# A vision tower's patch embedding, first expert stage and second attention with other operand shapes

## What was changed

Three parts of the kernel change, with the layouts of their inputs.

Embedding: the pixels are dealt to partitions so that the eight pixels of one partition have the same count. VectorE adds the squares of the upper four blocks to the lower four, then two to two, for both groups of the next pair at once; TensorE multiplies the two blocks left by one column of counts.

First experts: the rows of a tile are turned into a block of 128 features and one of 64, the latter copied twice (rows in memory are 64 columns longer for it). The weights become the stationary operand: six products with 128 rows and six with 64 rows, alternately on the lower and the upper half of the partitions, give the hidden tile turned. GELU runs in six instructions with a bias per partition, and its transposes and their copy fall away. The tile's expert weights are first copied to a fixed place, 768 columns by GpSimd and 384 by VectorE. The hidden and output tiles have two buffers.

Second attention: features are split 128 and 64 instead of 96 and 96; the 64-row products of queries, keys and values are placed on both halves where a partner exists. `outputs1(g - 2)` is issued ahead of `values1(g + 1)`.

The core of the diff:

```diff
+KA = 128
+KH = D - KA
+DX = D + KH
+ROW0 = DX + 2 * E0
...
+            def expert_weights0(t):
+                e = pool.value_load(etab0[t:t + 1, 0:1], min_val=0, max_val=E0 - 1)
+                if t >= 2:
+                    pool.wait_ge(s_hp, t - 1)
+                pool.tensor_copy(w1s[t % 2], w1_t[:, bass.ds(e * F0, F0)]).then_inc(s_w1s, 1)
+
+            pool.wait_ge(s_tab0, TAB0)
+            pool.wait_ge(s_w1, 16 * (E0 + 2))
+            expert_weights0(0)
+            expert_weights0(1)
             for t in range(NT):
+                if t + 2 < NT:
+                    expert_weights0(t + 2)
...
                     keys0(f)
                     values0(f)
+                if e + 1 < NP:
+                    squares(2 * e + 2)
                 if 0 <= r < NP:
                     router_turned0(r)
                 if 0 <= b < NP:
                     odds0(b)
                 if e + 1 < NP:
-                    squares(2 * e + 2)
+                    squares(2 * e + 3)
                 if 0 <= f < NP:
                     gate_exps0(f)
                     turned_picks0(f)
                 if 0 <= b < NP:
                     outputs0(b)
-                if e + 1 < NP:
-                    squares(2 * e + 3)
 
             use_tables(act, ACT.Gelu, 1)
             act.wait_ge(s_tab0, 1)
...
             def gelu(t):
                 act.wait_ge(s_hp, t + 1)
-                if t:
-                    act.wait_ge(s_hTp, t)
-                act.activation(hg[:, :].rearrange("p (b f) -> p b f", b=2), ps[:, 1:3, 0:F0 // 2], ACT.Gelu).then_inc(s_hg, 1)
+                act.wait_ge(s_b1c, t + 1)
+                if t >= 2:
+                    act.wait_ge(s_yp, t - 1)
+                for m in range(FB0):
+                    act.activation(hT0[t % 2][:, m, :], bank[1 + 2 * (t % 2) + m % 2][:, m // 2 * TS:(m // 2 + 1) * TS], ACT.Gelu,
+                                   bias=b1c[t % 2][:, m:m + 1]).then_inc(s_hg, 1)
...
             def queries1(p):
-                for n in range(3):
-                    act.wait_ge(s_qkp, 6 * p + n + 1)
+                for c, n in enumerate((0, 2, 1)):
...
+            def half_sums0(e):
+                n = 2 * e % XB
+                dve.wait_ge(s_xsq, 2 * e + 2)
+                dve.tensor_tensor(xsqs[0:KP, n:n + 2, 0:KB // 2 * R], xsqs[0:KP, n:n + 2, 0:KB // 2 * R],
+                                  xsqs[0:KP, n:n + 2, KB // 2 * R:KB * R], ALU.add).then_inc(s_fold, 1)
+
+            def quarter_sums0(e):
+                n = 2 * e % XB
+                dve.wait_ge(s_fold, 2 * e + 1)
+                dve.tensor_tensor(xsqs[0:KP, n:n + 2, 0:KB // 4 * R], xsqs[0:KP, n:n + 2, 0:KB // 4 * R],
+                                  xsqs[0:KP, n:n + 2, KB // 4 * R:KB // 2 * R], ALU.add).then_inc(s_fold, 1)
...
                     picked_rows0(f)
+                if e + 1 < NP:
+                    half_sums0(e + 1)
                 if e < NP:
                     embedded0(e)
+                if e + 1 < NP:
+                    quarter_sums0(e + 1)
...
-
-            def tile_hidden0(t):
-                dve.wait_ge(s_hTp, t + 1)
-                if t:
-                    dve.wait_ge(s_yp, t)
-                dve.tensor_copy(hTt.rearrange("p (b m) r -> p b (m r)", b=2), ps[:, 3:5, 0:3 * TS]).then_inc(s_hT, 1)
-
-            def tile_out0(t):
+                dve.tensor_copy(xt0[t % 2].rearrange("p k r -> p (k r)"), bank[(0, 7)[t % 2]][:, 0:2 * TS]).then_inc(s_tT, 1)
+
+            def tile_expert0(t):
                 e = dve.value_load(etab0[t:t + 1, 0:1], min_val=0, max_val=E0 - 1)
+                if t >= 2:
+                    dve.wait_ge(s_hg, FB0 * (t - 1))
+                dve.tensor_copy(b1c[t % 2][:, :], b1_t[:, bass.ds(e * FB0, FB0)]).then_inc(s_b1c, 1)
+                if t >= 2:
+                    dve.wait_ge(s_hp, t - 1)
+                dve.tensor_copy(w1hs[t % 2], w1h_t[:, bass.ds(e * (F0 // 2), F0 // 2)]).then_inc(s_w1hs, 1)
                 dve.wait_ge(s_xi0[t % NX0], 16 * (t // NX0 + 1))
+                if t >= 4:
+                    dve.wait_ge(s_yt0, t - 3)
+                dve.tensor_copy(gt0[t % 4][:, :], xin0[t % NX0][:, bass.ds(e + DX, 1)]).then_inc(s_gt0, 1)
+                if t >= 4:
+                    dve.wait_ge(s_ys0[t % 4], 16 * (t // 4))
+                dve.tensor_copy(dst0[t % 4][:, :], xin0[t % NX0][:, bass.ds(e + (DX + E0), 1)]).then_inc(s_dst0, 1)
+                return e
+
+            def tile_out0(t, e):
                 if t >= 2:
                     dve.wait_ge(s_yt0, t - 1)
-                dve.tensor_copy(gt0[t % 2][:, :], xin0[t % NX0][:, bass.ds(e + D, 1)]).then_inc(s_gt0, 1)
-                if t >= 4:
-                    dve.wait_ge(s_ys0[t % 4], 16 * (t // 4))
-                dve.tensor_copy(dst0[t % 4][:, :], xin0[t % NX0][:, bass.ds(e + (D + E0), 1)]).then_inc(s_dst0, 1)
-                dve.wait_ge(s_gt0, t + 1)
                 dve.wait_ge(s_yp, t + 1)
-                dve.tensor_tensor(yb0[t % 2][:, :], bank[5][:, 0:D], b2_t[:, bass.ds(e * D, D)], ALU.add).then_inc(s_yb0, 1)
-
+                dve.tensor_tensor(yb0[t % 2][:, :], bank[5 + t % 2][:, 0:D], b2_t[:, bass.ds(e * D, D)], ALU.add).then_inc(s_yb0, 1)
+
+            dve.wait_ge(s_w1, 16 * (E0 + 2))
+            experts = {}
             tile_rows0(0)
+            experts[0] = tile_expert0(0)
             tile_rows0(1)
-            tile_hidden0(0)
...
-                    dve.tensor_scalar(xn[s][0:R, :], h[0:R, 2 * p + s, :], mvh[p % 2][0:R, s, 0:1], rsh[p % 2][0:R, s:s + 1],
-                                      ALU.subtract, ALU.mult).then_inc(s_xn1, 1)
+                    dve.tensor_scalar(xn[s][0:R, 0:D], h[0:R, 2 * p + s, :], mvh[p % 2][0:R, s, 0:1], rsh[p % 2][0:R, s:s + 1],
+                                      ALU.subtract, ALU.mult)
+                    dve.tensor_scalar(xn[s][0:R, D:2 * KA], h[0:R, 2 * p + s, KA:D], mvh[p % 2][0:R, s, 0:1],
+                                      rsh[p % 2][0:R, s:s + 1], ALU.subtract, ALU.mult).then_inc(s_xn1, 1)
...
-                    pe.wait_ge(s_xsq, g + 1)
-                    for k in range(KB):
-                        mm = pe.matmul(bank[s][0:R, D + 1:D + 2], xsq[g % XB][0:KP, k, :], weff[0:KP, k, D:D + 1],
-                                       start=(k == 0), stop=(k == KB - 1))
+                    pe.wait_ge(s_fold, 2 * (g // 2) + 2)
+                    for k in range(KB // 4):
+                        mm = pe.matmul(bank[s][0:R, D + 1:D + 2], xsq[g % XB][0:KP, k, :], weff[0:KP, 0, D:D + 1],
+                                       start=(k == 0), stop=(k == KB // 4 - 1))
...
-            def hidden(t, e):
+            def hidden(t):
                 pe.wait_ge(s_tT, t + 1)
-                if t:
-                    pe.wait_ge(s_hg, t)
-                for b in range(2):
-                    for k in range(2):
-                        mm = pe.matmul(bank[1 + b][:, 0:F0 // 2], xt0[t % 2][0:HW + k, k, :],
-                                       w1_t[0:HW + k, :, :, :].rearrange("p e k f -> p (e k f)")
-                                       [:, bass.ds(e * (2 * F0) + (k * F0 + b * (F0 // 2)), F0 // 2)],
-                                       start=(k == 0), stop=(k == 1))
+                pe.wait_ge(s_w1s, t + 1)
+                pe.wait_ge(s_w1hs, t + 1)
+                if t >= 2:
+                    pe.wait_ge(s_hg, FB0 * (t - 1))
+
+                def to(m):
+                    return bank[1 + 2 * (t % 2) + m % 2][:, m // 2 * TS:(m // 2 + 1) * TS]
+
+                for m in range(FB0):
+                    pe.matmul(to(m), w1s[t % 2][:, m * 128:(m + 1) * 128], xt0[t % 2][:, 0, :], start=(m < 2), stop=False)
+                for m in range(FB0):
+                    of = slice(m % 2 * KH, (m % 2 + 1) * KH)
+                    mm = pe.matmul(to(m), w1hs[t % 2][of, m // 2 * 128:(m // 2 + 1) * 128], xt0[t % 2][of, 1, :],
+                                   start=False, stop=(m >= FB0 - 2))
                 mm.then_inc(s_hp, 1)
 
-            def turn_hidden(t):
-                pe.wait_ge(s_hg, t + 1)
-                if t:
-                    pe.wait_ge(s_hT, t)
+            def output(t, e):
+                if t >= 2:
+                    pe.wait_ge(s_yb0, t - 1)
                 for m in range(FB0):
-                    tr = pe.transpose(bank[3 + m // 3][:, (m % 3) * TS:(m % 3 + 1) * TS], hg[:, m * 128:(m + 1) * 128], ident[:, :])
-                tr.then_inc(s_hTp, 1)
-
-            def output(t, e):
-                pe.wait_ge(s_hT, t + 1)
-                if t:
-                    pe.wait_ge(s_yb0, t)
-                for m in range(FB0):
-                    mm = pe.matmul(bank[5][:, 0:D], hTt[:, m, :],
+                    pe.wait_ge(s_hg, FB0 * t + m + 1)
+                    mm = pe.matmul(bank[5 + t % 2][:, 0:D], hT0[t % 2][:, m, :],
                                    w2_t[:, :, :, :].rearrange("p e m d -> p (e m d)")[:, bass.ds(e * (FB0 * D) + m * D, D)],
```

(128 more changed lines are left out.)

97 lines of the change are left out of this document (54 added, 43 removed).

## What the kernel has to compute

```python
def _L0_tok_ref(x, ln_gamma, ln_beta, W, b):
    # shifts by one pixel left, right, down, up: C5 = 5 x 3 channels
    xs = jnp.concatenate([x] + [_shift(x, s) for s in shifts], axis=1)
    ...
    t = t.reshape(B, h * w, PATCH * PATCH * C5)
    mu = jnp.mean(t, axis=-1, keepdims=True)
    var = jnp.var(t, axis=-1, keepdims=True)
    tn = (t - mu) * jax.lax.rsqrt(var + EPS) * ln_gamma + ln_beta
    return jnp.einsum('bnp,pd->bnd', tn, W) + b

def _L0_ffn_ref(x, router_w, router_b, w1, b1, w2, b2, gamma, beta):   # E = 8, K = 2, D = 192, H = 768
    ...
    for e in range(E):
        h = jax.nn.gelu(jnp.einsum('bnd,dh->bnh', x, w1[e]) + b1[e], approximate=False)
        y_e = jnp.einsum('bnh,hd->bnd', h, w2[e]) + b2[e]
        out = out + y_e * we[..., e:e + 1]
    ...

def _L1_attn_ref(x, w_qkv, w_o):   # 12 heads of 64
    qkv = jnp.einsum('bpv,havn->bhapn', x, w_qkv)
    ...
    scores = jnp.einsum('bhqn,bhkn->bhqk', q, k) / scale
    attn = jax.nn.softmax(scores, axis=-1)
    out = jnp.einsum('bhqk,bhkn->bhqn', attn, v)
    ...
    return jnp.einsum('bpi,ij->bpj', out, w_o)

h = _L0_tok_ref(...)
h = h + _L0_attn_ref(_layernorm(h, axis=-1), ...)
h = h + _L0_ffn_ref(_layernorm(h, axis=-1), ...)
h = h + _L1_attn_ref(_layernorm(h, axis=-1), L1_attn_w_qkv, L1_attn_w_o)
h = h + _L1_ffn_ref(_layernorm(h, axis=-1), L1_ffn_router_w, L1_ffn_router_b, L1_ffn_corr_bias, L1_ffn_gWg, L1_ffn_gbg, L1_ffn_gWu, L1_ffn_gbu, L1_ffn_gWd, L1_ffn_gbd, L1_ffn_sWg, L1_ffn_sbg, L1_ffn_sWu, L1_ffn_sbu, L1_ffn_sWd, L1_ffn_sbd)
return h
_drawn_inputs = setup_inputs
def setup_inputs(seed=0):
import zlib
import numpy as np
out = dict(_drawn_inputs(seed))
spreads = {'L0_tok_ln_gamma': (1.0, 0.2),
'L0_tok_ln_beta': (0.0, 0.1),
'L0_tok_b': (0.0, 0.1),
'L0_ffn_router_b': (0.0, 0.1),
'L0_ffn_b1': (0.0, 0.1),
'L0_ffn_b2': (0.0, 0.1),
'L0_ffn_gamma': (1.0, 0.2),
'L0_ffn_beta': (0.0, 0.1),
'L1_ffn_router_b': (0.0, 0.1),
'L1_ffn_corr_bias': (0.0, 0.1),
'L1_ffn_gbg': (0.0, 0.314),
'L1_ffn_gbu': (0.0, 0.335),
'L1_ffn_gbd': (0.0, 0.1),
'L1_ffn_sbg': (0.0, 0.46),
'L1_ffn_sbu': (0.0, 0.403),
'L1_ffn_sbd': (0.0, 0.268)}
factors = {'L0_attn_Wqkv_w': 6.705,
'L0_attn_Wqkv_b': 8.0,
'L0_attn_sel_w': 4.854,
'L0_attn_sel_b': 31.193,
'L0_attn_out_w': 5.03,
'L0_attn_out_b': 6.073}
for name, (base, spread) in spreads.items():
noise = np.random.default_rng([zlib.crc32(name.encode()), seed]).standard_normal(out[name].shape)
drawn = base * np.exp(spread * noise) if base else spread * noise
out[name] = jnp.asarray(drawn.astype(out[name].dtype))
for name, factor in factors.items():
out[name] = (out[name] * factor).astype(out[name].dtype)
return out
```

## The kernel as it stood

| | |
|---|---|
| median of 3 runs | 1197.28 us (1196.38 to 1198.21) |
| the profiled execution's own time | 1205.07 us |
| its span | 1203.3 us |
| PE (TensorE) busy | 1053.0 us, 88% |
| PEld (weight loads) busy | 894.9 us, 74% |
| DVE (VectorE) busy | 586.2 us, 49% |
| POOL (GpSimd) busy | 497.9 us, 41% |
| ACT (ScalarE) busy | 387.0 us, 32% |
| mean granted TensorE clock | 0.897 of full speed |
| chain that ended last, PE's share | 72% |

### Profiler output for the unedited kernel

How to read it: one execution, slowest core, us unless ns; L and a number is a source line. 1 busy time by engine, 2 the same in 40 slices (tenths; PEclk the granted TensorE clock), 3 DMA queues, 4 the chain that set the end, 5 groups by cost and what they waited for, 6 DMA issues and landing times.

```text
span 1203.3 us, 22951 instructions
## 1 busy us (share of the span) xinstructions
PE 1053.0 (88%) x6733; PEld 894.9 (74%) x6733; DVE 586.2 (49%) x2014; ACT 387.0 (32%) x1303; POOL 497.9 (41%) x829
## 2 busy tenths in 40 slices
PE   5899999998659999999389999999996453999995
PEld 2889998997438777777378888888885443888885
DVE  4244546455323333333445666776554122666658
ACT  1122332232102222222135565555553010444420
POOL 1113545554521111111232235777767564566630
PEclk9878988897569999999789999999998565999998
DMA  6131223207411111111200000420002014545546
GB/s 227 49 98 50 65 71 110 70 18 179 124 57 42 36 42 38 38 39 38 75 23 12 12 12 25 120 82 27 27 31 76 26 40 122 141 137 140 137 142 194
DMA packets 50352, 90.06 MB, mean 75 GB/s; under 512 B 12665, under 2 KB 36549, under 8 KB 49818
## 3 DMA queue, kind: packets, MB, share of 16 engines
q1 hardware_dynamic: 37368, 62.34, 18.2%
q0 software_dynamic: 12480, 24.91, 6.4%
q10 hardware_dynamic: 384, 1.34, 0.4%
HBM read 61.90 MB, written 32.01 MB: 78 GB/s over the span
## 4 chain that ended last, share of the span: by engine, by line
PE 72%; POOL 10%; DVE 6%; issue 5%; DMA 3%; ACT 2%; SPq 1%; DVEq 0%; POOLq 0%; ACTq 0%
PE ps L2084 9%; PE ps L2103 7%; PE ps L1873 7%; PE ps L2140 6%; PE ps L2343 5%; POOL rows_x L914 4%; PE ps L2358 4%; PE ps L2148 3%; PE ps L1878 3%; PE ps L2095 2%; PE ps L2183 2%; PE ps L2158 2%; POOL arena L921 2%; PE ps L2332 2%; PE ps L1989 2%
## 5 line engine op out<-in xcount | busy, mean ns | idle before, releaser
L803 POOL DMA_INDIRECT rows_y<-arena,dst x43 | 41.6, 968 | 205.8 <-ACT arena L1095 201.6
L2084 PE MATMUL ps<-arena 96*128 (+1 forms) x344 | 120.2, 492 | 0.0
L960 POOL DMA_INDIRECT rows_y<-arena,dst x87 | 84.2, 968 | 64.3 <-issue 42.0
L1135 ACT ACTIVATE arena<-arena,nmx 108x108 f32<-108x108 f32 x264 | 97.4, 372 | 9.5 <-DVE nmx L1672 9.5
L914 POOL DMA_INDIRECT rows_x<-arena,pos x88 | 88.9, 1011 | 27.6 <-issue 22.7
L2103 PE MATMUL ps<-arena 128*128 x516 | 91.0, 326 | 1.8 <-DVE arena L1526 1.8
L1513 DVE COPY arena<-ps 128x768 f32<-128x768 f32 x43 | 41.1, 957 | 99.2 <-PE ps L2095 99.2
L2084 PEld LDWEIGHTS ps<-arena 96*128 96x128 f32 (+1 forms) x344 | 62.8, 193 | 35.6 <-issue 1.8
L1873 PE MATMUL ps<-arena 126*108 126x193 f32 x352 | 85.0, 404 | 3.2 <-issue 1.8
L2103 PEld LDWEIGHTS ps<-arena 128*128 128x128 f32 x516 | 82.8, 190 | 2.3 <-issue 2.1
L1873 PEld LDWEIGHTS ps<-arena 126*108 126x108 f32 x352 | 73.4, 220 | 8.7 <-issue 6.4
(11 more groups left out here) (288 smaller groups left out, 2319.4 us busy)
## 6 DMA issues: line engine op xcount, KB each, us to landing
arena<-rows_x SPq DMA_DIRECT2D x87, 112.0 KB, 2.0
arena<-in_x SPq DMA_DIRECT2D x22, 425.2 KB
arena<-in_w SPq DMA_DIRECT2D x16, 576.0 KB, 6.1
arena<-rows_y SPq DMA_DIRECT2D x21, 324.0 KB
arena<-rows_x SPq DMA_DIRECT2D x43, 104.0 KB, 1.9
arena<-in_tok_w SPq DMA_DIRECT2D x1, 3780.0 KB
yl<-rows_y SPq DMA_DIRECT2D x21, 162.0 KB
rows_x<-in_pad_c SPq DMA_DIRECT2D x24, 112.0 KB
```

The lines of the kernel that those rows point to most:

```text
L960: pool.indirect_dma_start(rows_y1, bass.IndirectOffsetOnAxis(dst1[t % NO][:, :], 0), yt1[t % NO][:, :], None).then_inc(s_ys[t % NO], 16)
L1135: ex = act.activation(p1[g % 2][0:R, head_at(n), :], sm[0:R, n, :], ACT.Exp, bias=nmx[g % 2][0:R, n:n + 1], accum_out=den[g % 2][0:R, head ...
L2084: mm = pe.matmul(bank[1 + b][:, 0:F0 // 2], xt0[t % 2][0:HW + k, k, :], w1_t[0:HW + k, :, :, :].rearrange("p e k f -> p (e k f)") [:, bass ...
```

## Expected

The prediction took TensorE to bound all three changed stages. Savings of 18 us (embedding), 52 (first experts) and 26 (second attention) summed to 96, giving 1101 us, range 1075 to 1135.

## Timing with the edit

Change in run time: -4.8%.

| | before | changed |
|---|---|---|
| median | 1197.74 us (1196.38 to 1205.22, 4 runs) | 1142.12 us (1139.12 to 1144.22, 4 runs) |
| ratio | | 0.9522, 95% interval 0.9475 to 0.9568 |
| a second series | 1202.93 us (11 runs) | 1141.4 us (1129.67 to 1145.31, 6 runs), ratio 0.9474 (0.9433 to 0.9514) |
| span of the profiled execution | 1203.3 us | 1141.9 us |
| PE busy | 1053.0 us | 983.1 us |

The change saves 56 us; 96 were forecast. The profiled execution of the kernel before took 1205.07 us, over 7 us above the median, so the spans of the two traces differ by more, 61 us.

The account below looks back on a forecast made before the run.

Parts of the forecast that it names:

- TensorE bounds all three stages: All three changed stages: TensorE sets the time, busy 185.6 of 193, 228 of 229 and 144 of 151 us.
- GpSimd and ScalarE come closer to the limit, so 26: Second attention: the 30 us counted from cheaper TensorE products was lowered to 26 for these two engines.
- The price of the attention's products, 1.38 us a group: Second attention, per group: query and key products save 0.73 us, value products 0.65; 22 groups make 30 us.
- A tile of the experts from 5.3 to about 4.0 us, 52 us in all: First experts: cheaper hidden products and no transposes (0.8 us); with some waiting, 1.2 us a tile over 43 tiles.
- Half-height products overlap on alternating halves: First experts' hidden products: 64-row products on alternating array halves overlap, 60 ns a 108-column record where 91 was priced.
- The embedding saves 18 us of 26: Embedding: two of eight one-column passes stay, saving up to 26 us; two added folds in VectorE's queue leave 18.
- The way to slower: First experts: GpSimd's 768-column copy takes 4 us, a tile 6.5 instead of 5.3, kernel 1205 us; chance of slower 0.03.

## Afterwards

### Why the forecast direction held and its size did not

The forecast was 1101 us, 96 below 1197; the kernel took 1142, 56 below. The main cause of what was gained is the first experts' stage, 38 of the 61 us by which the two traces differ (241.5 to 203.1 us): TensorE was busy all the time there, before and after, and its work per tile fell from 5.42 to 4.575 us. The main cause of what was missed is the second attention, which gave 6.8 us of the 26 forecast; the experts gave 14 us less than forecast, and the embedding 3.

**TensorE bounds all three stages.** This held for the experts, and in the embedding TensorE was idle only 13 of 221 us. In the second attention it was read from a stretch without the second router, and stood for the whole stage. While the router runs, a serial chain through GpSimd (0.9 us for each of three divisions, four scatters of 1 us a group) and VectorE takes 14.4 us a group in both kernels. In the kernel before this was only just more than TensorE's own 14.0 us; in the changed kernel TensorE needs 13.1, and the chain holds it up. Without the router's scatters nine groups took 117.4 us instead of 126.0; with them twelve took 170.5 instead of 168.1, so faster products bought nothing. TensorE was busy in 96% of a stretch of 118 us there all the same. Twice, at 730 and 788 us, it waited about 2 us for VectorE and then worked nearly 7 us at half clock, which counts as busy. Cutting GpSimd's division from 432 to 32 columns an instruction took 18 us from this stage in the changed kernel and 6 in the one before, and the twelve groups then took 155.4 us and 165.0; with the cut in both the change is worth 18.8 us in this stage. The failed step is "GpSimd and ScalarE come closer to the limit, so 26": it took 4 us off for what costs 12.

**The price of the attention's products, 1.38 us a group.** Measured 0.81 us where TensorE does pace: queries and keys 4.49 to 4.04 us, values 2.58 to 2.22. The count of column slots was right, but both kinds of product cost more than their columns were priced. Those of 64 rows: the two value products on the two halves take 0.83 us, where one product's time, 0.65, was counted. Those of 128 rows: six query and key products take 2.39 us, 199 ns a record of 216 columns, where those of 96 rows took 187 (4.49 us for 24). With the division cut in both kernels a group took 13.85 us and 12.99 on the mean of the stage, so 0.86 us less; over 22 groups, 19 us could be had where 30 were counted, and the chain kept 12 of them.

**A tile of the experts from 5.3 to about 4.0 us, 52 us in all.** Mechanism right, sizes wrong: 0.85 us saved a tile and not 1.2. Six full products of 128 columns take 1.54 us, not 1.3: a record of 128 columns takes 128 ns where 108 were worked out from records of 384 columns; why short records cost more no run here isolated. The six of half height take 0.87 us, not 0.65. The forecast had read 60 ns for a half-height record of 108 columns, which makes 0.85 us for twelve records of 128 columns, but it halved the full price in its place. Together the twelve products are hardly cheaper than the four they replace (2.41 against 2.59 us), and the gain is the six transposes, 0.71 us a tile from start to start, where their busy time of 0.8 was counted. Waiting for GpSimd's copy of the weights, for which something was allowed, did not occur: the copy took 0.84 us, and TensorE was busy in 193.8 of 194 us.

**Half-height products overlap on alternating halves.** Confirmed: with all of them on the lower half the kernel took 1168.2 us, with 30 us more in this stage, and each such record 128 ns, as long as a full-height one. The Trainium skill, TensorE: Matmul & The Clock Gate, in the table of its section "Why this matters for your kernels", says that a product of 32 rows takes as long as one of 128, and that the gain lies in several of them running at once. The trace agrees, for 64 rows: 1.53 us against 1.54 for twelve records.

**The embedding saves 18 us of 26.** Right in size, by luck in part: putting the eight passes back costs 18.2 us, but for another reason than the one given. That was VectorE's queue; TensorE's waits for VectorE's reduction just before the first attention's output products were 0.8 us a pair in both traces. What the profiled executions show instead is the clock: the ten-pair stretch lost 18 to 19 us of length times clock, but its mean clock fell from 0.85 to 0.80, and it became only 8.6 us shorter. The granted clock goes between 2.4 and 1.2 GHz there (1.00 and 0.50 in the rows); in one pair it fell at the end of the wait for the reduction and stayed low for some 10 us. With the router's logit products issued ahead of the first attention's output products, into that wait, the stretch took 193 us at 0.90, and the kernel 1118.3 us. The code without that edit ran at 0.80, 0.80, 0.83 and 0.86, so part of this is chance, but not all: ten runs of the changed kernel took 1129.7 to 1145.3 us, four with that edit 1116.2 to 1120.6. The Trainium skill, the same page, in its section "HAM oscillation — how this bites in real kernels", puts the falls down to TensorE's idle gaps, in its example waits of 3 to 5 us for data. Here the clock fell behind a wait of 0.8 us, in one pair at its end and in the next over 3 us later; and with the logit products in the wait it still fell in every second pair, while TensorE was busy throughout, behind a run of short products. So idle gaps are not the whole cause here; what sets a fall off no run here isolated.

**The way to slower.** A copy on GpSimd of 4 us would have made it; it took 0.84 us for 768 columns, below even the 1.4 estimated from a two-operand instruction.

### What to carry over

Read what bounds a stage in each of its phases: here a price from a stretch in which TensorE alone set the pace was carried over to a phase in which a chain through GpSimd of nearly the same length ran beside it, and 19 us of cheaper products gave 7. A high busy share does not rule such a chain out, least of all where the granted clock is below 1.00; the distance between the same products of two groups shows it. When products are cut into more and shorter ones, price them by rows of that length, not by the columns of long ones; what was surely gained were the instructions that went away. Where the granted clock moves, compare length times clock, and take the price of a part from medians of several runs.

### What the runs showed of the hardware

- A float32 record of 128 columns took 128 ns start to start, with 128 or with 64 rows; alternating between the halves of the rows brought 64-row records to 72 ns.
- The same instructions in the same order took 207.5 to 221.1 us in one stretch, at mean clocks of 0.86 to 0.80, with a product of length and clock of 177 to 178 us.
- TensorE counts as busy at half clock: while the second router ran in the changed kernel, nearly 7 us at 0.50 stood twice behind waits of 2 us, and a stretch in which the change gained nothing was 96% busy.
- GpSimd copied 768 float32 columns on 128 partitions in 0.84 us, less than the 0.9 us of its multiplication of 432 columns on 108.
- Issuing one group of products 1 us earlier, into a wait of 0.8 us, was worth 20 to 25 us in a kernel of 1142.
